# Projection by quarters, both tap tables ahead of the gate tables, and three reorderings in a looked-up language-model tower

### Which function is being tuned?

```python
# x: (32, 256) token ids below 128; all widths are 512, the inner width is 1024, d_ff 2048
h = rms_norm(rms_norm(emb_table[x], norm_weight) @ proj_weight.T)
# attention stand-in, on layernorm(h):
xi, gate = split(layernorm(h) @ w_in.T)               # 1024 channels each
xc = causal depthwise conv(xi, conv_w, 4 taps) + conv_b
h = h + (silu(xc) * D * silu(gate)) @ w_out.T
# feed-forward, on layernorm(h):
q = clip(round((layernorm(h) @ W1.T) / 0.1), -2**15, 2**15 - 1)
h = h + gelu(q * 0.1) @ W2.T
```

### What does the change do?

The projection weights arrive in four loads with a semaphore each, and each quarter is multiplied as it lands; the small loads of the norm weight and the embedding table move to ScalarE's queue, and there are 8 warming products at the start where there were 16. The second tap table's weights are loaded and multiplied ahead of both gate tables, and ScalarE and VectorE do both tap tables ahead of the gate ones. Three orders change further on: VectorE takes the first block's first `layer_stats` ahead of a gate multiply and its `layer_norm` ahead of a weight split; TensorE puts `look_up(1, 3)` behind the small product of the flag, and the flag's register load ahead of the last transpose; and block 1's `conv_and_norm` runs outside the loop in an order of its own, with `add_taps(2, 1)` behind two `layer_stats`.

```diff
-        proj_in = sem("proj_in")
+        proj_in = [sem(f"proj_in{k}") for k in range(KD)]
...
             sp.dma_start(cols_t, emb_cols).then_inc(cols_in, 16)
-            sp.dma_start(nw, norm_weight).then_inc(out_slot_dma[1], 16)
-            sp.dma_start(proj_t, proj_weight).then_inc(proj_in, 16)
-            sp.dma_start(emb, emb_table).then_inc(out_slot_dma[0], 16)
+            for k in range(KD):
+                sp.dma_start(proj_t[:, k, :], proj_weight[:, k, :]).then_inc(proj_in[k], 16)
...
             load_win(0)
             sp.dma_start(cw_bc, conv_w.partition_broadcast(P)).then_inc(cw_in, 16)
-            load_win(2)
             sp.dma_start(cb_bc, conv_b.partition_broadcast(P)).then_inc(cb_in, 16)
             load_win(1)
+            load_win(2)
+            sp.dma_start(ids_bc, seq_ids[0:4, :].partition_broadcast(P)).then_inc(seq_in, 16)
             sp.dma_start(d_bc, skip_d.rearrange("(k c) -> k c", k=2).partition_broadcast(P)).then_inc(d_in, 16)
             load_win(3)
-            sp.dma_start(ids_bc, seq_ids[0:4, :].partition_broadcast(P)).then_inc(seq_in, 16)
...
         def _(act):
+            act.dma_start(nw, norm_weight).then_inc(out_slot_dma[1], 16)
+            act.dma_start(emb, emb_table).then_inc(out_slot_dma[0], 16)
...
             def gate_table(i):
-                act.wait_ge(table_done, 2 * i + 2)
+                act.wait_ge(table_done, i + 3)
...
             tap_hi(0)
+            tap_hi(1)
             gate_table(0)
             gate_hi(0)
-            tap_hi(1)
             gate_table(1)
...
-                dve.wait_ge(table_done, 2 * i + 1)
+                dve.wait_ge(table_done, i + 1)
...
             tap_table(0)
             tap_lo(0)
-            gate_table(0)
             tap_table(1)
...
+            tap_lo(1)
+            gate_table(0)
             gate_lo(0)
-            tap_lo(1)
             gate_table(1)
...
             part_lo(2)
+            layer_stats(0, 0, 0)
             looked_gate(1, 1)
-            layer_stats(0, 0, 0)
+            layer_norm(0, 0, 0)
             part_lo(3)
-            layer_norm(0, 0, 0)
...
-            add_taps(2, 1)
-
             def conv_and_norm(n, slot_b, slot_n, conv, more):
                 b, m = n - 1, n + 1
-                if conv:
+                if isinstance(n, int) and n == 1:
+
+                    layer_stats(n, slot_n, 0)
                     silu(m, 0)
                     gate(m, 0)
-                layer_stats(n, slot_n, 0)
-                if conv:
+                    layer_stats(n, slot_n, 1)
+                    add_taps(m, 1)
+                    h_lo(m, 0)
                     silu(m, 1)
-                    h_lo(m, 0)
-                layer_stats(n, slot_n, 1)
+                else:
...
-            keep_warm(16)
-            pe.wait_ge(proj_in, 16)
-            pe.wait_ge(cols_scaled, KD)
+            keep_warm(8)
             for k in range(KD):
+                pe.wait_ge(proj_in[k], 16)
+                pe.wait_ge(cols_scaled, k + 1)
...
             table(0)
+            table(1)
             table(2)
-            table(1)
             table(3)
...
-            look_up(1, 3)
...
-            turn_xn(3)
+            look_up(1, 3)
             pe.wait_ge(low_known, 1)
             no_low = pe.value_load(low_flag[0:1, 0:1], min_val=0, max_val=1)
+            turn_xn(3)
```

More of the change, by code:

```diff
@@ L909, in _ @@
                     add_taps(2, 0)
-            add_taps(2, 1)
             def conv_and_norm(n, slot_b, slot_n, conv, more):
                 b, m = n - 1, n + 1
-                if conv:
+                if isinstance(n, int) and n == 1:
+                    layer_stats(n, slot_n, 0)
                     silu(m, 0)
                     gate(m, 0)
-                layer_stats(n, slot_n, 0)
-                if conv:
+                    layer_stats(n, slot_n, 1)
+                    add_taps(m, 1)
+                    h_lo(m, 0)
                     silu(m, 1)
-                    h_lo(m, 0)
-                layer_stats(n, slot_n, 1)
+                else:
+                    if conv:
+                        silu(m, 0)
+                        gate(m, 0)
+                    layer_stats(n, slot_n, 0)
+                    if conv:
+                        silu(m, 1)
+                        h_lo(m, 0)
+                    layer_stats(n, slot_n, 1)
                 layer_norm(n, slot_n, 0)
@@ L961, in activations @@
                         add_taps(n + 2, 1)
[L963 to L967, removed]
+            conv_and_norm(1, 0, TT, True, True)
+            activations(1, True)
+            with dve.Fori(0, NB - 4) as b:
+                slot_b = dve.snap(((b + 1) % 2) * TT)
+                slot_n = dve.snap((b % 2) * TT)
+                conv_and_norm(b + 2, slot_b, slot_n, True, True)
+                activations(b + 2, True)
             for n in (NB - 2, NB - 1):
```

### Where does the old version spend its time?

How to read it: one execution, slowest core, us unless ns; L and a number is a source line. 1 busy time by engine, 2 the same in 40 slices (tenths; PEclk the granted TensorE clock), 3 DMA queues, 4 the chain that set the end, 5 groups by cost and what they waited for, 6 DMA issues and landing times.

```text
span 1295.8 us, 15928 instructions
## 1 busy us (share of the span) xinstructions
PE 1280.8 (99%) x5879; PEld 578.8 (45%) x5879; DVE 830.3 (64%) x920; ACT 603.4 (47%) x622; POOL 493.9 (38%) x500
## 2 busy tenths in 40 slices
PE   8999899999999999999999999999999999999998
PEld 3444344444444444444444444444444444444444
DVE  4887957667585666758666675866657586663321
ACT  3878254362725427272543727345272634527061
POOL 1132653435455244544524353452525444240100
PEclk9999999999999999999999999999999999999999
DMA  9733994949779495977949597694949869580200
GB/s 375 304 114 128 256 265 114 274 149 244 206 195 269 112 236 188 241 216 180 283 106 254 172 235 227 170 284 110 268 154 243 228 166 247 146 219 0 49 16 34
DMA packets 242414, 248.75 MB, mean 192 GB/s; under 512 B 190675, under 2 KB 190803, under 8 KB 240342
## 3 DMA queue, kind: packets, MB, share of 16 engines
q0 software_dynamic: 45440, 163.60, 41.1%
q1 hardware_dynamic: 196950, 84.85, 29.3%
HBM read 183.63 MB, written 19.67 MB: 157 GB/s over the span
## 4 chain that ended last, share of the span: by engine, by line
PE 89%; DMA 3%; DVE 3%; ACT 2%; issue 1%; POOL 1%; SPq 1%; DVEq 0%; ACTq 0%
PE py L1069 32%; PE pf L1051 32%; PE pm L1027 24%; DMA w1t<-in_L_attn_w_in_dram 1%; DMA h_t<-th 1%; PE pf L1087 1%; ACT a_t L603 1%; ACT act L612 1%; ACT a_t L608 0%; DVE zbuf L789 0%; DVE zbuf L764 0%; ACT h_t L568 0%; SPq L330 0%; DVE zbuf L769 0%; PE pm L989 0%
## 5 line engine op out<-in xcount | busy, mean ns | idle before, releaser
L1051 PE MATMUL pf<-xn_t,w1t 128*128 128x512 f16 x2048 | 444.8, 379 | 0.1
L1069 PE MATMUL py<-w2t,a_t 128*128 128x512 f16 x2048 | 444.6, 379 | 0.0
L1027 PE MATMUL pm<-wot,h_t 128*128 128x512 f16 x1536 | 336.5, 380 | 3.4 <-DVE h L810 3.4
L834 DVE TENSOR_TENSOR a_t<-act,a_t 128x1024 f16<-128x1024 f32 x128 | 156.3, 1224 | 238.2 <-ACT act L612 238.1
L1051 PEld LDWEIGHTS pf<-xn_t,w1t 128*128 128x128 f16 x2048 | 200.3, 98 | 242.0 <-ACT a_t L603 0.8
L1069 PEld LDWEIGHTS py<-w2t,a_t 128*128 128x128 f16 x2048 | 200.4, 98 | 241.6
L789 DVE TENSOR_TENSOR zbuf<-zbuf,tapbuf 128x1024 f32<-128x1024 f32 x168 | 205.5, 1223 | 70.6 <-DMA tapbuf<-tap_rows,ids 66.2
L400 POOL DMA_INDIRECT tapbuf<-tap_rows,ids x168 | 201.8, 1201 | 93.5 <-DVE zbuf L789 51.0
L1027 PEld LDWEIGHTS pm<-wot,h_t 128*128 128x128 f16 x1536 | 150.6, 98 | 185.9 <-DVE h L810 3.9
L586 ACT ACTIVATE th<-zbuf 128x1024 f32<-128x1024 f32 x56 | 59.0, 1053 | 247.8 <-DVE zbuf L789 138.3
L603 ACT ACTIVATE a_t<-pf 128x1024 int16<-128x1024 f32 x128 | 130.6, 1020 | 87.5 <-PE pf L1051 87.4
(11 more groups left out here) (123 smaller groups left out, 513.1 us busy)
## 6 DMA issues: line engine op xcount, KB each, us to landing
out_dram<-out_sb SPq DMA_DIRECT2D x64, 256.0 KB, 5.6
a_t<-in_L_ffn_W_dram SPq DMA_DIRECT2D x6, 1024.0 KB, 7.1
w1t<-in_L_attn_w_in_dram SPq DMA_DIRECT2D x4, 1024.0 KB, 16.4
tapbuf<-tap_rows,ids POOLq DMA_INDIRECT x168, 6.1
h<-in_L_attn_conv_w_dram SPq DMA_DIRECT2D x1, 2048.0 KB, 12.9
a_t<-in_L_attn_w_out_dram SPq DMA_DIRECT2D x2, 1024.0 KB, 24.4
tap_rows<-w2t SPq DMA_DIRECT2D x4, 512.0 KB, 12.1
xn_t<-act SPq DMA_TRANSPOSE x120, 4.2
```

What stands on the lines that cost most here:

```text
L834: nc.vector.tensor_tensor(a_t[:, 1, 2 * p:2 * p + 2, :], act32[:, p % 2, :, :], a_t[:, 0, 2 * p:2 * p + 2, :], ALU.subtract).then_inc(a_lo ...
L1027: mm = nc.tensor.matmul(pm[t % 2][:, :], h_t[:, s, k, t * P:(t + 1) * P], wot[:, w, k, :], start=(k == 0 and s == w), stop=(k == KI - 1 an ...
L1051: mm = nc.tensor.matmul(pf[p % 2][:, j, :], w1t[:, w, k, cols], xn_t[:, s, k, :], start=(k == 0 and w == s), stop=(k == KD - 1 and (w, s) ...
L1069: mm = nc.tensor.matmul(py[t % 2][:, :], a_t[:, s, k, tile], w2t[:, w, k, :], start=(k == 0 and s == w), stop=(k == KF - 1 and (s, w) == p ...
```

### How fast was the old version?

| what | value |
|---|---|
| timed, median of 3 | 1301.29 us |
| profiled execution, its own time | 1297.6 us |
| span of its trace | 1295.8 us |
| PE busy | 1280.8 us (99%) |
| DVE busy | 830.3 us (64%) |
| ACT busy | 603.4 us (47%) |
| POOL busy | 493.9 us (38%) |
| granted TensorE clock, mean | 0.999 |
| granted TensorE clock, 132 to 136 us | 0.71 |
| granted TensorE clock, 136 to 140 us | 0.87 |

### What was predicted before the run?

The prediction took TensorE to bound the steady part, unchanged, with gains only before about 135 us. It summed 5.1 + 1.1 + 0.3 = 6.5 us off 1301.3, so 1294.8 us, range 1289.5 to 1300.

### What happened to the run time?

Run time went up by 0.81%.

The changed kernel takes 1312.15 us (median of 6 runs, 1308.56 to 1313.42), the kernel before 1300.69 us (median of 6, 1298.37 to 1306.05): a ratio of 1.0081, 95% interval 1.006 to 1.0102. It is slower by 0.8%, where 1294.8 us was forecast. The profiled run spans 1311.6 us against 1295.8.

A forecast was written before the change was run, and what follows sets the result against it.

The forecast's parts named there:

- The stop of 3.38 us in mix goes, and 1.70 us of clock with it: Before TensorE's third mix tile: first bank read first, free near 128; 3.38 us stop and 1.70 clock go, 5.1 together.
- TensorE then runs into ffn_down without waiting: After mix, going into ffn_down: no wait follows, so all of the 5.1 us lies on the path.
- Tap additions moved later starve the next tiles: Counter-case: late gate tables hold gate multiplies 3 us more, later additions starve block's next tiles; 1303 us, chance slower 0.04.
- The wait ahead of the first transpose: Before the first transpose of the normalised rows: wait of 2.00 us, 1.1 less through earlier statistics and normalisation.
- The start: Kernel start: tables 1.5 to 2 us sooner, first lookup 3; later gate tables leave 0 to 1.5, likeliest 0.3.

### Why was the prediction wrong?

**The main cause.** The new VectorE order in block 1 makes the kernel slow. With that order alone the kernel before took 1311.37 us against 1299.23 (ratio 1.0086); the changed kernel with only that order put back took 1302.2 us (1.0026). In the trace it is one stop of TensorE, 15.1 us between the second and third tile of ffn_down, and 2.1 us more for a lower granted clock behind it (64 multiplications in 16.09 us for 13.98). Take off the 3.38 and 1.70 us that were won and the 1.06 us by which mix starts earlier, and 11.1 us are left, by which TensorE begins ffn_up of block 1 later.

**"The stop of 3.38 us in mix goes, and 1.70 us of clock with it" was right.** Mix ran its 96 multiplications in 20.88 us, without a stop and at a granted clock of 1.00.

**"TensorE then runs into ffn_down without waiting" is the step that failed.** TensorE stood for 15.1 us there. I looked at the wait that was removed and not at the next thing TensorE needs from VectorE, its read of ffn_down's first bank. Two rows of the kernel before, TensorE's and VectorE's, show how close that was:

```profile
145.63 27.79 PE L1069 MATMUL py<-w2t,a_t 128*128 128x512 f16 x128
156.52 0.68 DVE L840 SCALAR_TENSOR_TENSOR out_sb<-py,h 128x512 f32<-128x512 f32 x1
```

The read ended at 157.2 us (156.52 + 0.68), and TensorE needed it after its first 64 multiplications, at 159.6 (145.63 + 13.98): 2.4 us to spare. By my estimate from these rows, bringing TensorE 5.1 us forward relative to mix's start could win 2.4 us at most as long as VectorE kept its pace. With the first bank read first and the tap additions right behind, every gather and transpose landing within 7.1 us, a stop of 4.75 us stood at just that point, and the time was that of before (1301.76 us, ratio 1.0012).

**"Tap additions moved later starve the next tiles" was named as the strongest way to the other side, and mis-sized.** I had it cost the gain and some more, 1303 us, with a chance of 0.04 for a slower kernel; it cost 1312.15. Measured from mix's start, the gate multiply of the next tile came at 19.7 us before (139.35 - 119.67) and at 31.7 in the changed kernel (150.30 - 118.61), 12.0 us later, and VectorE's read of the first ffn_down bank 12.2 us later (49.1 for 36.9). With the transposes of that stretch cut to small copies the gate multiply came at 25.0 (142.46 - 117.47). So 5.3 us of the 12.0 are the order: the additions free the tap buffers later, three gathers wait for that, and the gate gather is issued behind them, 18.9 us after mix's start where it was 13.5. The other 6.7 us are transposes and gathers in flight together: the gate gather landed 12.8 us after its issue, and in 6.0 with the transposes cut. The stop is then 2.9 us that TensorE's early arrival alone would have brought (it needs the bank 34.7 us after mix's start, 20.72 and 13.98, and at VectorE's old pace could go on at 37.6) and 12.2 of lateness, 15.1 together. The same sum gives 8.4 us with the transposes cut (5.5 of lateness, 8.42 measured) and 4.8 with the additions second (1.9 of lateness, 4.75 measured).

The gate gather's place in the queue does not explain it by itself: with it issued ahead of the three tap gathers, it landed in 4.8 us, but the next gather took 13.7, TensorE stood for 11.3 and 6.0 us, and the kernel took 1317.8 us.

The Trainium skill, "DMA: Bandwidth & Descriptors", section "Issuing engines are not separate DMA queues", says that transfers started by the scalar, sync and GpSimd engines run on the same 16 DMA engines and interleave. The trace agrees as far as GpSimd's gather landed in 12.8 us beside SyncE's transposes and in 6.0 with these cut.

**The wait ahead of the first transpose** was to shrink by 1.1 us. It fell from 2.00 to 0.24 us, and the transpose came 1.55 us earlier; at mix of block 1 1.06 us of that were left. One trace doesn't show such a gain for certain: in the six traces of kernels with the new start, mix of block 1 began between 117.28 and 120.62 us, in the two with the old one at 119.08 and 119.67.

**The start** was to win 0.3 us, with the first lookup 3 us sooner. Projection by quarters did bring the first tap table 1.6 us forward (13.17 for 14.79), within the 1.5 to 2 forecast. But the lookup came at 31.49 us where it was at 31.33: I had not counted that TensorE computes both gate tables ahead of it (24.63 us on), nor that it would stand for the second tap table's weights, which landed at 19.66: 2.83 us, with a granted clock of 0.68 from 20 to 24 us. The first silu was to come at 36 to 37 us and came at 37.54. That the start gave nothing is close to the 0.3 forecast, but partly by luck: TensorE had no head start left at its first lookup that the later gate tables could have used up. With all of the change but block 1's order, the kernel was no faster than before (1302.2 against 1299.23 us).

**Even without any stop the time did not fall.** With the tap additions right behind the first statistics and the first two bank reads of ffn_down moved up as well, TensorE ran through mix and ffn_down and began ffn_up 6.5 us earlier than in the kernel before, and the time was 1300.85 against 1300.74 us. ScalarE was then held by gathers and came late: in ffn_up of block 1 a wait of 2.15 us and 1.7 of clock behind it, in ffn_up of block 2 a wait of 2.2. By block 2's mix 2.3 of the 6.5 us were left, and the second wait took those.

What stays open: why transposes beside gathers land in 5.3 to 6.1 us in this stretch in the order of before and in 12.6 in the changed one. Such slow landings are not new: from 200 to 1250 us of the kernel before, gate gathers land in 4.2 to 12.4 us and transposes of h in 3.1 to 17.5 (medians 4.9 and 5.6), and TensorE loses 0.1 us there. What the order of block 1 changed is that they fall where TensorE has nothing to spare. The cut copies took away the transposition and 7/8 of the bytes at once, so which of the two slows the gathers isn't told apart.

### What carries over to other kernels?

Before a wait of the busiest engine is removed, look up the next thing it needs from the same helper engine and how much earlier than needed that comes: the spare there (2.4 us here), not the length of the wait (5.1 us with its clock), bounds the gain. When work that frees a gather's buffer moves later, follow the in-order queue of gathers behind it, and what else will be in flight when they go out.

### What was not expected of the hardware?

- A gather of 512 KB landed in 12.8 us beside SyncE's transposes and in 6.0 with these cut; a transpose of h (256 KB) landed in 12.6 us there, and in 3.2 us when it went out at 130.87 with no gather beside it at first. The Trainium skill, "Advanced Engine Details and Errata", section "X-Bar Transpose (TRN2)", says that transposing DMAs are as fast as regular ones on this chip. The trace agrees for the two side by side, 12.6 us the transpose and 12.8 the gather, and in the later blocks of the kernel before 256 KB took 5.6 us by a transpose and 5.7 by a store (medians). Whether regular copies of as many bytes would slow the gathers as much, no run here shows.
- A stop of 15.1 us brought the granted clock from 1.00 (2.4 GHz) to 0.50 (1.2 GHz) in the first 4 us behind it, with 1.00 again from 176.4 us on: 2.1 us of time. That price hardly grew with the stop: 1.70 us behind 3.38 us in the kernel before, 2.8 behind 4.75, 2.2 behind 8.42. Nor was it always paid: with the bank reads moved up, a stop of 2.15 us in block 1's ffn_up cost 1.70 and one of 2.2 us in block 2's none, at a granted clock of 1.00 in the 8 us behind it. At the start a wait of 2.83 us in the changed kernel was followed by 8 multiplications in 5.09 us, and one of 2.95 at the same place, in the kernel with the transposes cut, by 8 in 3.70.
